# Spreading TensorE's odd jobs in an attention and mixture-of-experts kernel, and moving a table's reuse to a later unit

**Trace summary.** One profiled execution on the slowest core, in us unless ns is written; L12 is line 12 of the kernel. 1 busy time (PEld: TensorE's weight loads), 2 busy tenths in 40 slices (PEclk: granted clock), 3 DMA queues, 4 the chain that ended last, 5 costly groups with the idle time before them and its releaser, 6 DMA issues.

```text
span 374.0 us, 6788 instructions
## 1 busy us (share of the span) xinstructions
PE 340.4 (91%) x2746; PEld 134.1 (36%) x2749; DVE 130.6 (35%) x493; ACT 272.2 (73%) x327; POOL 111.7 (30%) x146
## 2 busy tenths in 40 slices
PE   7779999999999999999999999998589999999590
PEld 4322222222232222122222353343234677786240
DVE  4855123226344213613110752443641122222042
ACT  2579999999999999999999999997122442222014
POOL 9100350301100440200260206304155076647522
PEclk9989999999999999999999999999659999999896
DMA  4767539970030013400010001000003243331253
GB/s 141 202 194 191 128 137 376 388 211 2 1 89 4 21 37 88 117 0 3 7 52 2 2 2 37 23 3 30 1 30 115 92 142 121 128 115 43 60 206 112
DMA packets 21629, 34.15 MB, mean 91 GB/s; under 512 B 2685, under 2 KB 15484, under 8 KB 21468
## 3 DMA queue, kind: packets, MB, share of 16 engines
q1 hardware_dynamic: 15980, 16.64, 15.3%
q0 software_dynamic: 5184, 16.34, 12.8%
q10 hardware_dynamic: 432, 0.72, 0.6%
HBM read 13.12 MB, written 14.27 MB: 73 GB/s over the span
## 4 chain that ended last, share of the span: by engine, by line
ACT 45%; PE 43%; DVE 6%; issue 2%; DMA 2%; POOL 1%; DVEq 0%; ACTq 0%; POOLq 0%
ACT probs L656 43%; PE bank L747 10%; PE s L950 7%; PE s L955 7%; PE s L736 6%; PE s L695 3%; PE bank L779 1%; DVE qk_max L1050 1%; PE bank L808 1%; PE bank L695 1%; DMA xt_sb<-in_x_t 1%; DVE stats L1181 1%; PE s L703 1%; PE bank L765 1%; POOL by_slot L580 1%
## 5 line engine op out<-in xcount | busy, mean ns | idle before, releaser
L656 ACT ACTIVATE probs<-s 128x1024 f32<-128x1024 f32 x256 | 236.7, 1174 | 5.6 <-PE s L736 3.8
L747 PE MATMUL bank<-probs,v_aug 128*16 128x512 f32 (+1 forms) x1280 | 135.9, 515 | 1.3 <-DVE v_aug L1074 0.8
L549 POOL DMA_INDIRECT by_rank<-pay,row_idx x32 | 31.2, 977 | 82.2 <-DVE pay L1273 74.0
L679 ACT ACTIVATE probs<-s 128x512 f32<-128x512 f32 x32 | 19.1, 597 | 45.5 <-PE s L950 45.5
L736 PE MATMUL s<-q_all,toep 64*128 64x256 bf16 (+1 forms) x384 | 46.2, 311 | 3.1 <-ACT probs L656 0.2
L736 PE MATMUL s<-q_all,k_all 64*128 64x512 bf16 x256 | 42.2, 387 | 2.8 <-ACT probs L656 1.3
L747 PEld LDWEIGHTS bank<-probs,v_aug 128*16 128x16 f32 x1280 | 24.5, 95 | 46.3 <-issue 38.8
L580 POOL DMA_INDIRECT by_slot<-xt_sb,meta_to x32 | 30.8, 963 | 23.5 <-DVE xt_sb L1383 13.6
L736 PEld LDWEIGHTS s<-q_all,toep 64*128 64x128 bf16 x384 | 13.3, 94 | 49.8 <-ACT probs L656 40.3
L955 PE MATMUL s<-w_g,probs 128*128 128x128 f32 x256 | 29.8, 275 | 0.8 <-ACT probs L679 0.8
L955 PEld LDWEIGHTS s<-w_g,probs 128*128 128x128 f32 x256 | 29.1, 192 | 1.6 <-issue 1.6
(11 more groups left out here) (193 smaller groups left out, 275.1 us busy)
## 6 DMA issues: line engine op xcount, KB each, us to landing
by_rank<-xg POOLq DMA_DIRECT2D x1, 8580.0 KB, 27.5
w_g<-in_w SPq DMA_DIRECT2D x16, 256.0 KB, 3.0
q_all<-part SPq DMA_DIRECT2D x24, 128.0 KB, 5.3
toep<-in_bias_toeplitz SPq DMA_DIRECT2D x1, 2048.0 KB, 10.1
v_aug<-by_slot SPq DMA_DIRECT2D x4, 512.0 KB, 5.4
k_all<-part SPq DMA_DIRECT2D x12, 128.0 KB, 2.5
toep<-part SPq DMA_DIRECT2D x12, 128.0 KB, 2.5
xb<-in_x_rows POOLq DMA_DIRECT2D x1, 1024.0 KB, 7.6
```

The source lines that it names most:

```text
L549: pool.indirect_dma_start(out=by_rank, in_=pay[k][:, t, :], in_offset=None, out_offset=bass.IndirectOffsetOnAxis(ap=row_idx[:, k, t:t + 1] ...
L656: nc.scalar.activation(probs[:, at:at + GROUP, :], GROUPS[g % BUFS], ACT.Exp, scale=SCALE).then_inc(probs_ready, 1)
L679: nc.scalar.activation(h_t[c % 2][:, f, :], SLOTS[f], ACT.Gelu).then_inc(gelu_done, 1)
L747: last = nc.tensor.matmul(bank[OW * hh:OW * hh + VW, u % 2, 0:nt * P], v_aug[:, b * KC + c, h * VW:(h + 1) * VW], probs[:, at, i * nt * P: ...
```

**Old kernel.**

| What | Value |
|---|---|
| Median of three runs | 373.75 us (373.38 to 375.89) |
| Profiled execution | 375.78 us, span 374.0 us |
| TensorE (PE) busy | 340.4 us, 91% |
| ScalarE (ACT) busy | 272.2 us, 73% |
| L656, exponentials, 256 | 236.7 us busy; idle before them 5.6 us |
| VectorE, GpSimd busy | 130.6 us, 111.7 us |
| Chain that ended last, turning of a unit's outputs (L765) starts at | 41.82 (in unit 1), 57.38 (in unit 2), 72.90 (in unit 3), 102.30 us (in unit 5) |
| Exponentials in that chain | x44 in 40.34 us from 119.42 us |
| Turning of values (L757) in that chain, two pieces | 1.09 us each, at 26.46 and 30.59 us |
| TensorE's granted clock, 22 to 30, 30 to 262, 262 to 270, 270 to 278 us | 0.79, 1.00, 0.66, 0.50 |

**Task.**

```python
# x: (2, 1024, 128), 16 heads of 8; bias_table: (255, 16)
attn = softmax(q @ k.T * 128 ** -0.5)            # q, k, v = x @ W.T, by heads
attn = attn + bias_table[rel_idx]                # added AFTER the softmax, so out = attn @ v
out  = attn @ v                                  #   splits into softmax @ v + bias @ v
x    = layernorm(x + layernorm(out) * gamma + beta)
logits = x @ Wr.T                                # 8 experts, top 2 of each token
# tokens sorted by expert, cut in 8 equal chunks of 512 rows, each through its expert
h  = gelu(chunks @ W1[e]);  eo = h @ W2[e]       # 128 -> 512 -> 128
x  = layernorm(x + scatter_add(eo * weight))
```

**Modification.** The eight corrections, four in unit 1 and four in unit 2 before, are put two each in units 1, 2, 4 and 6, behind chunks 3 and 7. The second batch's values are turned by halves behind chunks 1, 3, 5 and 7 of unit 0 instead of whole behind 1 and 3. The second batch's sums move from unit 6 to unit 7, the routing logits are split behind chunks 5 and 6, ranks go behind chunk 5. On GpSimd the fill of `toep` moves behind the first two inverse roots. VectorE's copies follow.

```diff
@@ -66,8 +66,8 @@
 SAFE = 36.0
 CONST_STEPS = 26
 
-CORRECTIONS = {1: [(0, 0), (0, 1), (0, 2), (0, 3)], 2: [(1, 0), (1, 1), (1, 2), (1, 3)]}
-CORRECTION_CHUNKS = [3, 4, 6, 7]
+CORRECTIONS = {1: [(0, 0), (0, 1)], 2: [(0, 2), (0, 3)], 4: [(1, 0), (1, 1)], 6: [(1, 2), (1, 3)]}
+CORRECTION_CHUNKS = [3, 7]
 
 SPLITS = {1: (1, 0), 2: (1, 1), 4: (0, 0), 5: (0, 1)}
 
@@ -527,13 +527,13 @@
                 nc.gpsimd.tensor_tensor(rstd[:, 0:n], var_eps[:, 0:n], expo[:, 0:n], ALU.pow).then_inc(rstd_ready, 1)
 
             for it, (_, first, nt) in enumerate(ITS):
-                if it == 0:
-                    pool.wait_ge(corr_ready, B * NG)
-                    nc.gpsimd.memset(toep[:].rearrange("p h c -> p (h c)"), ONES_PAIR).then_inc(k_filled, 1)
                 for k in range(2):
                     pool.wait_ge(var_ready, it * 2 + k + 1)
                     settle(pool)
                     inverse_roots(nt)
+                if it == 0:
+                    pool.wait_ge(corr_ready, B * NG)
+                    nc.gpsimd.memset(toep[:].rearrange("p h c -> p (h c)"), ONES_PAIR).then_inc(k_filled, 1)
                 pool.wait_ge(x1_ready, it + 1)
                 settle(pool)
                 tiles = slice(first, first + nt)
@@ -751,8 +751,8 @@
                 if c == KC - 1:
                     last.then_inc(unit_done, 1)
 
-            def turn_values(slot, i):
-                for c in range(4):
+            def turn_values(slot, i, cs=range(4)):
+                for c in cs:
                     tok = (4 * i + c) * P
                     last = nc.tensor.matmul(slot[:, c * E:(c + 1) * E], xt_sb[:, tok:tok + P],
                                             wqkv_sb[:, 2 * E:3 * E], start=True, stop=True)
@@ -770,7 +770,6 @@
                 n = b * NG + g
                 if n == 0:
                     pe.wait_ge(aux_loaded[0], 16)
-                    pe.wait_ge(v_copied, 4)
                 if n > 0:
                     pe.wait_ge(corr_copied, n)
                 for kc, cols in ((KC - 1, slice(0, 2 * P)), (KC - 2, slice(P, 2 * P))):
@@ -802,12 +801,13 @@
                     last = nc.tensor.transpose(bank[:, 0, t * P:(t + 1) * P], y_ln[:, t, :], ident[:])
                 last.then_inc(y_ln_turned, 1)
 
-            def route_logits(it):
+            def route_logits(it, tiles=None):
                 pe.wait_ge(y_ln_t_copied, it + 1)
-                for t in range(ITS[it][2]):
+                for t in range(ITS[it][2]) if tiles is None else tiles:
                     last = nc.tensor.matmul(bank[:, 0, t * NE:(t + 1) * NE], y_ln_t[:, t * P:(t + 1) * P], wr_c[:],
                                             start=True, stop=True)
-                last.then_inc(logits_ready, 1)
+                if t == ITS[it][2] - 1:
+                    last.then_inc(logits_ready, 1)
 
             def route_ranks(it):
                 pe.wait_ge(mask_ready, it + 1)
@@ -819,20 +819,21 @@
                     last = nc.tensor.matmul(o, tri[:], mask[:, t, :], start=False, stop=True)
                 last.then_inc(ranks_ready, 1)
 
+            def corrections_to(u):
+                return sum(len(done) for at, done in CORRECTIONS.items() if at <= u)
+
             def bank_is_free(u):
 
                 if u == 0:
                     pe.wait_ge(v_copied, 2)
                 elif u == 1:
-                    pe.wait_ge(v_copied, 4)
+                    pe.wait_ge(v_copied, 6)
                 else:
                     pe.wait_ge(out_read, u - 1)
                 if u - 1 in CORRECTIONS:
-                    pe.wait_ge(corr_copied, sum(len(done) for at, done in CORRECTIONS.items() if at < u))
+                    pe.wait_ge(corr_copied, corrections_to(u - 1))
                 if u == 4:
                     pe.wait_ge(bias_ready, 2)
-                if u == 7:
-                    pe.wait_ge(base_read, 2)
                 if u == 8:
                     pe.wait_ge(bias_ready, 4)
                 if u > 4 and u % ITER_UNITS == 2:
@@ -848,11 +849,13 @@
                     turn_outputs(u - 1)
                 if u > 0 and c == (5 if short else 3):
                     pe.wait_ge(out_read, u)
-                if u == 0 and c in (1, 3):
-                    if c == 3:
-                        pe.wait_ge(v_copied, 3)
-                    turn_values(bank[:, 1, :], 2 + c // 2)
+                if u == 0 and c % 2 == 1:
+                    if c > 1:
+                        pe.wait_ge(v_copied, c // 2 + 2)
+                    turn_values(bank[:, 1, :], 2 + c // 4, range(c // 2 % 2 * 2, c // 2 % 2 * 2 + 2))
                 if u in CORRECTIONS and c in CORRECTION_CHUNKS:
+                    if it >= 0 and u % ITER_UNITS == 2 and c == CORRECTION_CHUNKS[1]:
+                        pe.wait_ge(ranks_read, it + 1)
                     correction(*CORRECTIONS[u][CORRECTION_CHUNKS.index(c)], 1 - u % 2)
                 if u == 3 and c == 3:
                     sums(0, 0)
@@ -861,19 +864,23 @@
                     if c == 7:
                         pe.wait_ge(bias_ready, 1)
                     turn_correction(0, c // 2 - 2, 0)
-                if u == 6 and c == 6:
-                    pe.wait_ge(ranks_read, 1)
-                    sums(1, 1)
-                if u == 7 and c in (4, 6):
-                    if c == 6:
+                if u == 7 and c == 3:
+                    sums(1, 0)
+                if u == 7 and c in (5, 7):
+                    pe.wait_ge(base_read, 2)
+                    if c == 7:
                         pe.wait_ge(bias_ready, 3)
                     turn_correction(1, c // 2 - 2, 0)
                 if it >= 0 and u % ITER_UNITS == 1:
                     if c == (5 if short else 3):
                         turn_y(it)
-                    if c == (7 if short else 5):
+                    if c == 7 and short:
                         route_logits(it)
-                if it >= 0 and u % ITER_UNITS == 2 and c == (5 if short else 4):
+                    if c in (5, 6) and not short:
+                        route_logits(it, range(2 * c - 10, 2 * c - 8))
+                if it >= 0 and u % ITER_UNITS == 2 and c == 5:
+                    if u in CORRECTIONS:
+                        pe.wait_ge(corr_copied, corrections_to(u) - 1)
                     route_ranks(it)
 
             pe.wait_ge(bank_read, 1)
@@ -1122,9 +1129,13 @@
 
             copy_values(1, bank[:, 1, :])
             split(raw[0], 0, HIGH)
-            copy_values(2, bank[:, 1, :])
-            copy_values(3, bank[:, 1, :])
-            dve.wait_ge(v_copied, 4)
+            for i in range(4):
+                half = i % 2
+                dve.wait_ge(v_ready, 3 + i)
+                nc.vector.tensor_copy(v_slots(2 + i // 2)[:, 2 * half:2 * half + 2],
+                                      bank[:, 1, 2 * half * E:(2 * half + 2) * E].rearrange("p (c h d) -> p c h d", c=2, d=D)
+                                      ).then_inc(v_copied, 1)
+            dve.wait_ge(v_copied, 6)
             for b in range(B):
                 va = v_aug[:, b * KC:(b + 1) * KC, :].rearrange("p c (h w) -> p h w c", w=VW)
                 vs = [vsum[:, b, k].rearrange("p (h d) -> p h d", d=D) for k in range(3)]
@@ -1289,6 +1300,7 @@
                 if u == 8:
                     dve.wait_ge(bias_ready, 4)
                 if u == 7:
+                    take_base(1, 0)
                     own(nc.vector.tensor_copy(bias_out[:, KC + 2:2 * KC, :], ubase[:, 1, 2:3, :].broadcast_to([P, KC - 2, E])))
                     for st in range(2):
                         add_correction(1, st, 0)
@@ -1298,10 +1310,14 @@
                     center(it)
                     if short:
                         copy_unit(u)
+                    elif u in CORRECTIONS:
+                        copy_corrections(CORRECTIONS[u][:1], 1 - u % 2)
                     first_norm(it)
                     if short:
                         take_unit(u)
                     else:
+                        if u in CORRECTIONS:
+                            copy_corrections(CORRECTIONS[u][1:], 1 - u % 2)
                         second_norm(it)
                         read_unit(u)
                 elif it >= 0 and u % ITER_UNITS == 1:
@@ -1317,9 +1333,11 @@
                     else:
                         read_unit(u)
                 elif it >= 0 and u % ITER_UNITS == 2:
+                    if u in CORRECTIONS:
+                        copy_corrections(CORRECTIONS[u][:1], 1 - u % 2)
                     take_ranks(it)
-                    if u == 6:
-                        take_base(1, 1)
+                    if u in CORRECTIONS:
+                        copy_corrections(CORRECTIONS[u][1:], 1 - u % 2)
                     read_unit(u)
                 else:
                     read_unit(u)
```

**Effect.** The edit cost 2.9% of the run time.

The changed kernel takes 384.73 us, median of six runs (384.1 to 387.96), against 373.94 us for the kernel before (six runs): a ratio of 1.0292, 95% interval 1.0249 to 1.0335. It is slower by 10.8 us.

A forecast was written before the change was run, and what follows sets the result against it. The prediction took ScalarE to pace the attention stage, with batch 1 stopped by the late bias-table fill and transfers. It summed 373.75 - 2.5 + 8.5 + 1.5 = 381.3 us, range 377.5 to 384.5.

The forecast's parts named there:

- ScalarE paces the stage: Attention stage: ScalarE's exponentials set the pace, 0.917 us a group, 14.7 us a unit of 16 groups.
- spread corrections: Units 1 and 2: TensorE falls behind under four corrections each; spreading them gives back about 0.85 us twice, 1.7 us.
- halved value turnings: Unit 0: turning values by halves leaves half of 2 x 1.09 us for chunks where TensorE has room, up to 1 us.
- Fill, 20 transfers, landing: Before batch 1: fill 3.5 us, key issues 8.8, query and maxima issues 5.4, landing some 2.4; operands at about 149.6 us.
- the early gain: Early attention units: about 2.5 us gained together, said to shift both ends of the later stop alike.
- The 0.65 us for the correction: End of unit 6: time allowed for the eighth correction after 128.64 us, ending the bias table's last use at 129.3 us.
- A stop of 8.5 us: Start of batch 1: ScalarE runs dry near 141.5 us and waits about 8.5 us for operands.
- 1.5 us for the clock: After the stop: TensorE's clock probably falls, and restarting below speed costs an estimated 1.5 us.
- The two groups in hand: Batch 1's start: ScalarE still has two groups to work on at 139.6 us, so runs dry near 141.5 us.
- the sum of 381.3 us: Whole kernel: 373.75 us less 2.5 gain, plus 8.5 stop and 1.5 restart, the predicted time.
- The way to the other side: Before batch 1: transfers land within 8 us of the fill, the stop all but vanishes, 371.5 us; no separate chance given.

**Why the direction and the main cause were right and the size was not.**

The main cause of the outcome is the late reuse of the bias table's buffer. The eighth correction moved from 69.4 to 127.3 us; behind it stand, in series, the fill (3.5 us), SyncE's issue of 12 key transfers and 8 of queries and maxima (13.8 us) and the landing of the last (2.2 us). Batch 1's first scores start at 147.3 us, and ScalarE, which paces the stage, idles 9.4 us. With this delay alone put into the kernel before, no other job moved, it took 386.57 us against 375.82 us; with the 8 transfers issued ahead of the fill in the changed kernel it took 375.63 us. Idle and slower restart together, this stop costs 9.7 us of trace (from the sixtieth of the 256 exponentials to the last, 190.4 us in the changed kernel, 180.8 us in the kernel before and 180.7 us with both stops removed). The second cause is a stop early in unit 1, where VectorE's sums of the values stand ahead of its copy of unit 0's output: 3.95 us. The spreading gives back 2.4 us. Together that is 373.94 + 9.7 + 3.95 - 2.4 = 385.2 us, against 384.73 us measured.

- **ScalarE paces the stage; spread corrections (1.7 us) and halved value turnings (up to 1 us) give back about 2.5 us.** Right, if the two waits are taken away: with the queries' transfers ahead of the fill and the value sums behind the copy of unit 0's output, the changed kernel takes 372.84 us against 375.82 us, 3.0 us less. Traces without a low clock in unit 0 say 2.4 us, from 57.1 us with nothing moved to 54.75 us with the work spread and the sums out of the way. In the trace with both waits gone 52 exponentials from 27.72 us take 0.92 us each, close to the 0.917 us of the stage's undisturbed part, where the kernel before took 0.97 us each from 54.53 to 77.85 us (24 of them).
- **Fill, 20 transfers, landing: operands at 149.6 us less the early gain.** Right as a mechanism. From the start of the fill to the scores 20.1 us were counted (3.5 + 8.8 + 5.4 + 2.4) and 19.6 us measured (127.7 to 147.3). That the moment agrees as well, 147.3 against 149.6 - 2.5 = 147.1 us, is luck: in this trace the early stop had used up the early gain, and the attention had begun 1.2 us sooner. The 0.65 us for the correction was the author's estimate; in the trace of the kernel before the last correction's 16 products took 0.83 us (from 68.85 us). From the end of the last issue to the scores it took 2.2 us, and in the trace with the late fill alone the last transfer landed 2.53 us after its issue.
- **A stop of 8.5 us and 1.5 us for the clock, 10 us.** Measured 7.65 us and 1.8 us, 9.4 us of idle in the changed kernel, and 11.1 us with the late fill alone. The two ends given for the stop, 141.5 and 149.6 us, are 8.1 us apart and not 8.5 us. The two groups in hand can be read from the trace of the kernel before: at 139.6 us the 127th exponential had just started (139.33 us), the 128th, the last of batch 0, followed at 140.23 us and ended at 141.4 us. In the changed kernel the 128th ended at 140.3 us, and ScalarE had nothing more to do until 147.96 us. The clock was lower behind the stop in both traces. In the kernel before, TensorE waited 2.24 us up to 263.86 us, and the granted clock went from 1.00 in 262 to 264 us to 0.66 in 264 to 266 us and 0.50 in 266 to 280 us. In the changed kernel TensorE stood 8.1 us up to 147.31 us, and the clock was 1.00 in 142 to 144 us and 0.50 in 144 to 150 us, 0.62 over the eight. The first value products behind the stop (eight of them, from 147.85 us) took 1.91 us with 0.50 granted, where the eight at 152.82 us took 1.05 us with 1.00 granted. The term of 1.5 us for the restart was the author's estimate, and no run shows that figure: behind the stop ScalarE idled 1.36 + 0.43 = 1.8 us in the changed kernel and 2.40 + 0.65 = 3.05 us with the late fill alone.
- **Turning the values by halves is worth up to 1 us. This is the step that failed**, and with it the sum of 381.3 us, 3.4 us under the measured 384.73 us. The turning itself gave about the gain that was named: up to the twelfth exponential 10.4 us instead of 11.3 us, in the two traces without a low clock in unit 0 and without the stop. But the step looked at TensorE alone and did not follow the last half to VectorE, whose program puts 4.2 us of value sums between that half and the copy of unit 0's output. For this wait the sum has no term. The sums ended at 40.2 us, TensorE wanted the copied output at 38.55 us and stood 2.29 us, its granted clock fell (0.79 in 38 to 46 us), and ScalarE idled 3.7 us. With the sums behind the copy, the changed kernel took 382.96 us in runs where the kernel before took 375.82 us (ratio 1.0181 instead of 1.0292), and its first 59 exponentials took 54.75 us instead of 58.70 us. With these 3.95 us in it, the sum would have come to 385.2 us.
- **The way to the other side, transfers much quicker than counted,** did not come about: SyncE needs 0.6 to 0.7 us to issue each key or query transfer (8.26 / 12 = 0.69, 3.79 / 6 = 0.63), and of the 19.6 us from the fill to the scores the issue of the 20 was 13.8 us and the landing of the last 2.2 us. With 8 of them issued ahead of the fill the stop was gone.

**What to carry to other kernels.**

When a job moves, follow the buffer that it is the last to read, through fill, queue and landing, up to the next reader: here 70 us of slack went when a job of 0.8 us was moved. SyncE issued its transfers in the program's order, so those of the queries, ready early, waited behind those of the keys, which were not; 8 transfers moved ahead of one wait brought back 9.7 us in the traces. And do the same on every engine's program for what is merely finished later: here VectorE's copy of unit 0's output, at 40.10 us, stood in the program behind 4.2 us of value sums that it has no use for, and TensorE waited 2.29 us for it.

**What was not expected of the hardware.**

A short stop of TensorE cost more than its length: 2.29 us of it became 3.7 us of idle on ScalarE. In the changed kernel TensorE waited 2.29 us for VectorE's copy, and ScalarE, with buffers ahead, idled 2.36 us for that and then 0.87 and 0.43 us more, as the next products ran at the lower clock (1.91 instead of 1.05 us for eight, with 0.50 granted in 42.3 to 44.1 us) and TensorE, busy 7.8 to 8.0 us of every 8 behind it, had little room to catch up. At unit 8 the tail behind the long stop was 1.36 + 0.43 us in the changed kernel, 2.40 + 0.65 us with the late fill alone, and 1.36 + 1.55 us in the changed kernel with the value sums moved behind the copy. TensorE's timeline of the run with the late fill alone shows why it is not one figure: two groups of value products, and a turning that takes 1.12 us instead of 0.66 us, fell into the slow stretch.

```profile
147.33 0.61 PE L737 MATMUL s<-q_all,toep 64*128 64x512 bf16 x2 [9.04 <-DMA q_all<-maxima]
147.87 1.91 PE L748 MATMUL bank<-probs,v_aug 128*16 128x512 f32 x8
149.71 1.12 PE L787 MATMUL bank<-ident,corr_t 128*128 128x128 f32 x4
...
151.73 1.91 PE L748 MATMUL bank<-probs,v_aug 128*16 128x512 f32 x8
```

TensorE's clock also fell in unit 0 of some executions and not of others: in the profile of the kernel before 0.57 was granted in 22 to 26 us, and in that of the same kernel with only the late fill added 1.00. Up to the sixtieth exponential this cost 58.66 - 57.13 = 1.5 us. What decides it is open.

One of SyncE's twelve key issues took 1.89 us instead of 0.60 us in the run with the late fill alone; what held it up is not known.
